# One core, a graph layer: x + h of the last step but one ahead of the last gathered ends' statistics, its store in the regular order

## The edit

VectorE computes both halves of x + h of step 47 in the body of step 48, behind the normalisation of step 47's ends and ahead of the statistics of step 48's ends. Before, both stood in the body of step 49: one half inside the statistics, behind the instruction that feeds the square root, the other behind the normalisation of the last ends. SyncE stores both halves in the loop, in step 48's turn, where it stores x + h of every other step; before, it stored them with those of step 48, behind its waits for the last gathers and behind five loads for stage two.

```diff
                     store_hu(sp, s - 1, 0)
-                    if s < STEPS - 1:
-                        for n in range(2):
-                            store_xh(sp, s - 1, n)
+                    for n in range(2):
+                        store_xh(sp, s - 1, n)
...
                 load_xh(sp, 0, 0)
-                for s in (z - 1, z):
-                    for n in range(2):
-                        store_xh(sp, s, n)
+                for n in range(2):
+                    store_xh(sp, z, n)
...
-                    def in_root(i):
-                        if i == 2:
-                            x_plus_h(STEPS - 2, (STEPS - 2) % 4, 0, (STEPS - 2) // 4)
-
-                    statistics(s, slot, between if below(s, STEPS - 1) else nothing if below(s, STEPS) else in_root)
+                    statistics(s, slot, between if below(s, STEPS - 1) else nothing)
                     if at_least(s, 1):
                         normalise(s - 1, prev)
-                    if not below(s, STEPS):
-                        x_plus_h(s - 2, (s - 2) % 4, 1, (s - 2) // 4)
+                    if not below(s, STEPS - 1):
                         for i in (8, 9):
                             between(i)
```

## What the kernel has to compute

```python
h = jnp.maximum(_layernorm(x, axis=-1), 0.0)          # x: 50000 x 128, float32
msg_input = jnp.concatenate([h[src], h[dst], edge_attr], axis=-1)   # 25000 edges, dst sorted
m = jax.nn.relu(msg_input @ Wm1 + bm1)
messages = jax.nn.relu(m @ Wm2 + bm2)
agg = jax.ops.segment_sum(messages, dst, num_segments=N)
u = jax.nn.relu(jnp.concatenate([h, agg], axis=-1) @ Wu1 + bu1)
return x + h + (u @ Wu2 + bu2)
```

## The kernel as it stood

| | before |
|---|---|
| time, median of 3 runs | 759.56 us |
| profiled execution: its own time | 761.36 us |
| profiled execution: span in the trace | 759.6 us |
| busy PE / DVE / ACT / POOL, share of the span | 90% / 83% / 81% / 69% |
| DMA, mean rate over the span | 284 GB/s |
| L562, x + h of 128 x 512, 98 times | 746 ns mean |
| store of x + h to its scratch (256 KB), issue to landing | 3.4 us median |

### Its profile

How to read it: one execution, slowest core, us unless ns; L and a number is a source line. 1 busy time by engine, 2 the same in 40 slices (tenths; PEclk the granted TensorE clock), 3 DMA queues, 4 the chain that set the end, 5 groups by cost and what they waited for, 6 DMA issues and landing times.

```text
span 759.6 us, 16981 instructions
## 1 busy us (share of the span) xinstructions
PE 683.0 (90%) x2566; PEld 369.4 (49%) x2567; DVE 630.2 (83%) x2210; ACT 617.3 (81%) x1434; POOL 525.0 (69%) x740
## 2 busy tenths in 40 slices
PE   0398999999999999989989998978999999999997
PEld 0154555555545454545445454544465554555453
DVE  4797888888888877887888887755899989999886
ACT  0498888888888788888878888857888888888885
POOL 7777777777777777777777777713577565665663
PEclk9999999999999999999999999989999999999999
DMA  5798898989988898889878888753999999999998
GB/s 132 190 312 284 289 299 289 299 292 296 290 299 277 273 293 278 283 273 288 280 251 289 290 282 272 246 198 111 304 311 283 304 314 341 354 351 347 342 361 302
DMA packets 118762, 215.89 MB, mean 284 GB/s; under 512 B 18858, under 2 KB 20268, under 8 KB 118732
## 3 DMA queue, kind: packets, MB, share of 16 engines
q1 hardware_dynamic: 106188, 189.87, 73.5%
q0 software_dynamic: 12544, 25.72, 13.2%
HBM read 135.56 MB, written 79.96 MB: 284 GB/s over the span
## 4 chain that ended last, share of the span: by engine, by line
DMA 42%; issue 22%; PE 14%; POOL 7%; ACT 7%; DVE 3%; POOLq 2%; ACTq 2%; SPq 1%; DVEq 0%
DMA xg<-x_in,hu_i 40%; POOL xg L422 6%; PE bank L1059 4%; PE bank L1026 4%; PE bank L1027 3%; ACT dist L987 2%; ACT high L978 2%; POOLq L202 1%; ACT u_t L1011 1%; DVE xg L570 1%; DMA extremes_scratch<-ext 1%; POOL low L894 1%; DMA b_out<-bu_in 1%; DMA hu_i<-hu_scratch 1%; ACT zn L646 1%
## 5 line engine op out<-in xcount | busy, mean ns | idle before, releaser
L422 POOL DMA_INDIRECT xg<-x_in,hu_i x392 | 375.0, 957 | 119.8 <-DMA xg<-x_in,hu_i 104.5
L894 POOL TENSOR_TENSOR low<-msgs,high 128x128 fp32r<-128x128 f32 x259 | 131.4, 520 | 83.4 <-ACT high L978 80.2
L646 ACT ACTIVATE zn<-xn,shift,rstd 128x128 f32<-128x128 f32 x392 | 160.2, 482 | 1.9 <-DVE shift L553 1.9
L1026 PE MATMUL bank<-hot,low 128*128 128x512 f32 x259 | 133.9, 517 | 12.2 <-POOL low L894 5.2
L511 DVE BATCH_NORM_STATS2 bn<-xg 128x6 f32<-128x128 f32 x392 | 80.5, 277 | 46.6 <-DMA xg<-x_in,hu_i 46.6
L924 DVE TENSOR_SCALAR hot<-node,dst_f,minus_base 128x512 fp32r<-128x512 f32 x185 | 103.4, 598 | 15.2 <-issue 7.5
L768 PE MATMUL bank<-ht,w_uh 128*128 128x512 f32 x196 | 106.0, 623 | 9.7 <-ACT xh_i L665 4.9
L570 DVE TENSOR_SCALAR xg<-xg,rstd,shift 128x128 f32<-128x128 f32 x392 | 106.3, 363 | 1.8
L1027 PE MATMUL bank<-hot,high 128*128 128x512 f32 x259 | 102.2, 395 | 0.0
L1059 PE MATMUL bank<-u_t,w_out 128*128 128x512 f32 x196 | 100.8, 596 | 0.2 <-ACT u_t L1011 0.2
L502 DVE BATCH_NORM_STATS2 bn<-xn 128x6 f32<-128x128 f32 x392 | 94.2, 275 | 0.0
(11 more groups left out here) (91 smaller groups left out, 1066.0 us busy)
## 6 DMA issues: line engine op xcount, KB each, us to landing
xh_o<-x_t_in SPq DMA_DIRECT2D x98, 256.0 KB
xh_scratch<-xh_o SPq DMA_DIRECT2D x98, 256.0 KB, 3.4
hu_i<-hu_scratch SPq DMA_DIRECT2D x98, 256.0 KB, 4.5
xh_i<-xh_scratch SPq DMA_DIRECT2D x98, 256.0 KB, 4.4
out<-xh_o SPq DMA_DIRECT2D x98, 256.0 KB, 4.5
xn<-x_in SPq DMA_DIRECT2D x48, 512.0 KB, 5.9
hu_scratch<-xh_i SPq DMA_DIRECT2D x85, 256.0 KB
xg<-x_in,hu_i POOLq DMA_INDIRECT x392, 3.1
```

Of the source, the lines that this page charges most:

```text
L422: pool.indirect_dma_start(xg[:, slot, t, :], None, x, bass.IndirectOffsetOnAxis(ap=ends_all[:, s, t:t + 1], axis=0), engine_sem=s_made).th ...
L646: ins = act.activation(zn[:, slot % 2, t - 8, :], xn[:, slot, t - 8, :], ACT.Relu, bias=shift[:, slot % 2, t:t + 1], scale=rstd[:, slot % ...
L894: return pool.tensor_tensor(low[:, at, :], msgs[:, k, :], high[:, at, :].bitcast(F32), ALU.subtract)
L1026: pe.matmul(to, low[:, at, :], hot[:, at, :], start=start, stop=False, skip_group_check=True)
```

## Expected

TensorE's in-order queue, waiting 3.22 us for x + h, was taken as the bound. Some 4.9 us earlier plus 0.6 us gave about 5.5 us; with half a microsecond allowed for contention, 759.6 became 754.5 us, range 753.0 to 757.0.

## Measured

| | before | after |
|---|---|---|
| median | 759.65 us (7 runs) | 753.17 us (7 runs) |
| lowest to highest | 757.04 to 761.27 us | 752.31 to 756.76 us |
| profiled execution: span | 759.6 us | 755.0 us |
| last w_dst pair of step 47 to the last w_uh pair of stage one, starts | 501.56 to 518.88: 17.32 us | 502.41 to 513.59: 11.18 us |
| first copy of stage two on ScalarE to the span's end | 520.53: 239.1 us | 515.24: 239.8 us |

The account below looks back on a forecast made before the run.

Parts of the forecast that it names:

- the head start: Stage two's earlier start once TensorE no longer waits for x + h: about 5.5 us, before the allowance for contention.
- The last ends wait 5.1 us for TensorE, not for their data: Where the stages meet: last ends normalised by 505.75 us, their transposes only at 510.85, behind two matmul pairs.
- The clock comes back with the wait gone: Two matmul pairs behind TensorE's wait: full clock instead of 0.50, half of their 1.92 and 1.91 us.
- The last ends' transposes start 4.9 us earlier, and 0.6 us more comes behind: On TensorE: start some 4.9 us earlier, and at full clock take some 0.6 us less than 1.75.
- The sum: TensorE from 502.70: 0.63 and 0.63 for the halves, about 0.96 and 0.96 for the pairs, giving 505.9 us.
- VectorE has room for 1.5 us: Ahead of the last statistics: two x + h of 0.75 us fit the 1.99 us wait for the last gather.
- The half that leaves the statistics gives nothing back: On VectorE: the x + h half inside the last statistics filled a wait for the square root; moving it gains nothing.
- Half a microsecond for stores that meet the last gathers: Allowance for contention: two 256 KB stores now start beside the last gathers, which might land later.
- Stage two shifts as a whole: What follows the last ends' transposes, up to stage two's start, hangs on them; stage two shifts about 5.5 us.
- the feared rival: Gathers land 3.4 us later, DMA-bound stage two swallows the rest; time stays 759.6 us (within 0.3%: chance 0.09).

## Afterwards

### Why the prediction was right, and where it was out

The cause is shown: TensorE, which takes its work in program order, had two matmul pairs and the transposes of the last ends (the edges' end rows gathered last) queued behind the second half of the last nodes' transposes, and that half waited 3.22 us for an x + h which VectorE had put behind the last ends' normalisation. Computing x + h ahead of the last statistics took 6.14 us from TensorE's stretch between step 47's ends and the last matmul of stage one (17.32 to 11.18 us), and the kernel went from 759.65 to 753.17 us, a ratio of 0.9932 [0.9911, 0.9952]. 754.5 us was predicted, in a range of 753.0 to 757.0. That is 5.1 us less than before; measured are 5.2 by the ratio and 6.5 by the medians. The closeness of the first is partly luck: the head start was summed 0.6 us too small, and the half microsecond taken off it was put down to stores that turned out to delay nothing there.

- *The last ends wait 5.1 us for TensorE, not for their data.* Right. With the kernel before changed only in that TensorE ran the two pairs ahead of the waiting half, 3.87 us of the 6.14 came, at a ratio of 0.9968 [0.9950, 0.9985].
- *The clock comes back with the wait gone.* Right: the granted clock from 507 to 510 us went from 0.50 to 1.00, 1.2 to 2.4 GHz. With the wait kept and filled by three matmuls of no use, the clock stayed at 1.00, the stretch shortened by 2.80 us and the kernel took 757.74 us beside 758.63. So of the 6.14 us, 2.80 are the clock, and the other 3.34 come only with the wait gone. The Trainium skill's page "TensorE: Matmul & The Clock Gate", section "HAM oscillation — how this bites in real kernels", describes waits between pieces of work after which the next piece starts at the half clock, and advises a loop order that keeps TensorE at the full clock; the trace agrees with the first, with matmul pairs of 1.92 and 1.91 us behind the wait and 1.10 and 1.02 without it.
- *The last ends' transposes start 4.9 us earlier, and 0.6 us more comes behind.* The first term was mis-sized: against step 47's last matmul pair on its ends (w_dst) they moved from 9.29 us behind it to 3.68, that is 5.61 us; the second was 0.53, start to start, with the 0.19 us in it that the weight load for the second half of those ends waited for VectorE. Two things made the difference. The sum added the rows' times end to end, where rows of TensorE overlap: 0.63 + 0.63 + 0.96 + 0.96 makes 3.18 us, and the starts of the same work lie 2.82 us apart (503.27 to 506.09). And the first half of the nodes' transposes had waited too: before, it started 1.14 us behind the w_dst pair, after, 0.86; its own x + h had ended at 502.56 us, just ahead of its start at 502.70.
- *VectorE has room for 1.5 us.* Right: 1.99 us of waiting for the last gather became 0.82. There is little room left: the first half of the last ends is normalised some 0.6 us ahead of its transposes, the second half is already what they wait for.
- *The half that leaves the statistics gives nothing back.* Right: with that half alone moved early, VectorE waited 0.83 us for the square root in its place, and the ratio was 0.9997 [0.9978, 1.0015].
- *Half a microsecond for stores that meet the last gathers.* It was not needed there. The last gather took 3.7 us from its issue to its statistics before (497.07 to 500.80) and 3.7 after (498.13 to 501.79), with the two stores issued between. With the stores put back behind the loads and x + h kept early, TensorE's stretch was 11.19 us, the same. That kernel took 755.20 us, 0.9944 [0.9918, 0.9971]; whether the stores' place gives something elsewhere (0.9 us between the two ratios, within their noise) stays open.
- *Stage two shifts as a whole.* Borne out in the main. Its second to fourth loads of x + h were issued from 517.40 us instead of 522.70, its next loads of h @ Wu1 from 521.97 instead of 527.25. From its first copy on ScalarE to the end it took 239.1 us before and 239.8 after, and 236.7 to 238.5 in the other four profiled executions, with no order by their head start (the one with x + h early and its stores put back, 4.6 us ahead in its trace, took 238.5). So the feared rival, a stage two bound by DMA that swallows the head start, did not come true, though the DMA engines were busy to 92% and more from 530 to 745 us in both kernels. That it swallows some of it is not excluded: by the ratios the kernels gained less than their stretch in each of the four that shortened it (5.2 us for 6.14, 4.2 for 6.13 with the stores put back, 2.4 for 3.87 with the pairs first, 1.6 for 2.80 with the wait filled), about 1 to 2 us less each. The upper ends of the intervals, 6.8, 6.2, 3.8 and 2.9 us, reach the stretch or all but reach it, so this may be noise; it stays open.

### What to carry to other kernels

On an in-order engine, look at what is queued behind the instruction that waits, not only at the wait: here a wait of 3.22 us, with two matmul pairs behind it that needed nothing of what was awaited, cost 6.14 us, 2.80 of them through the clock. Behind a wait of TensorE like this one, read the granted clock before the busy time; if the next work runs at half the clock, price the wait with that loss, and test it by filling the wait with matmuls into a free bank. When two chains nearly tie, the chain of waits jumps to the other one, and its shares change far more than the time.

### What the runs showed that was not expected

The shares of the chain by engine are no measure of what changed. Section 4 of the page, before and then after:

```profile
DMA 42%; issue 22%; PE 14%; POOL 7%; ACT 7%; DVE 3%; POOLq 2%; ACTq 2%; SPq 1%; DVEq 0%
```

```profile
PE 35%; DMA 22%; issue 16%; ACT 12%; DVE 6%; POOL 3%; POOLq 2%; ACTq 2%; SPq 1%; DVEq 1%
```

DMA's share fell by nearly half and TensorE's more than doubled, with 0.7% of the time gone and the same work on every engine (PE busy 683.0 and 682.5 us). The chain is followed back from the end; where it used to turn to the last gathers, and through them to the gathers of the steps before, it keeps to TensorE through this place. The two are nearly level there: TensorE comes some 0.6 us behind the first half of the last ends and waits 0.19 us for the second.

And an addition of work saved time: three more matmul calls, 2.74 us of them, in a wait that ended no earlier, brought a ratio of 0.9979 [0.9962, 0.9996]. The granted clock behind the wait was 1.00 instead of 0.50; the order of the work behind it was that of before.
